# Attention context ahead of the turned probabilities, and the exponent ahead of their copies

**Profiler page.** How to read it: one execution, slowest core, us unless ns; L and a number is a source line. 1 busy time by engine, 2 the same in 40 slices (tenths; PEclk the granted TensorE clock), 3 DMA queues, 4 the chain that set the end, 5 groups by cost and what they waited for, 6 DMA issues and landing times. The chain is left out here.

```text
span 2646.0 us, 38312 instructions
## 1 busy us (share of the span) xinstructions
PE 2432.4 (92%) x13376; PEld 1953.0 (74%) x13376; DVE 1561.4 (59%) x3293; ACT 1274.0 (48%) x2111; POOL 1116.6 (42%) x1504
## 2 busy tenths in 40 slices
PE   6989999999999999999999999999999999999944
PEld 5777778787777868777787877778787877778733
DVE  2465756657575655757566565756656575755611
ACT  2435363635546364554636354463635445363620
POOL 2112534435363444535344453535444353534442
PEclk8999999999999999999999999999999999999967
DMA  4623344353424434342433434253343424343131
GB/s 131 197 85 73 93 115 121 106 129 109 106 76 122 118 108 122 110 115 66 130 114 110 119 109 118 65 136 112 109 120 107 120 87 113 105 114 101 40 81 48
DMA packets 185573, 281.70 MB, mean 106 GB/s; under 512 B 30639, under 2 KB 101423, under 8 KB 184359
## 3 DMA queue, kind: packets, MB, share of 16 engines
q1 hardware_dynamic: 164423, 252.40, 30.2%
q0 software_dynamic: 20960, 26.85, 7.6%
HBM read 184.59 MB, written 161.68 MB: 131 GB/s over the span
## 5 line engine op out<-in xcount | busy, mean ns | idle before, releaser
L1023 PE MATMUL dense<-w_g,x2T 128*128 128x512 f32 x1536 | 389.9, 404 | 59.8 <-DVE x2T L1441 43.8
L650 POOL TENSOR_SCALAR vep<-mv 128x1 f32<-128x1 f32 (+1 forms) x262 | 50.8, 194 | 828.9 <-DVE mv L1314 819.0
L1023 PEld LDWEIGHTS dense<-w_g,x2T 128*128 128x128 f32 x1536 | 288.9, 192 | 142.9 <-issue 53.1
L1023 PE MATMUL dense<-xT,w_q 128*128 128x512 f32 x1536 | 385.8, 400 | 3.4 <-ACT q_phase L873 1.9
L1023 PE MATMUL dense<-w_v,xT 128*128 128x512 f32 x1536 | 375.0, 397 | 12.0 <-ACT v_rows L914 12.0
L1023 PEld LDWEIGHTS dense<-w_v,xT 128*128 128x128 f32 x1536 | 281.8, 188 | 71.8 <-ACT v_rows L914 15.3
L1023 PEld LDWEIGHTS dense<-xT,w_q 128*128 128x128 f32 x1536 | 280.2, 189 | 67.1 <-ACT q_phase L873 8.1
L682 POOL DMA_INDIRECT x_rows<-q_phase,sidx x128 | 200.7, 1568 | 296.6 <-ACT q_phase L873 153.6
L1023 PE MATMUL dense<-xT,w_k 128*128 128x512 f32 x1152 | 288.4, 399 | 19.9 <-DVE dtmp L1425 19.9
L1023 PEld LDWEIGHTS dense<-xT,w_k 128*128 128x128 f32 x1152 | 210.7, 190 | 77.6 <-DVE dtmp L1425 34.8
L1553 DVE SCALAR_TENSOR_TENSOR k_pairs<-dense,bk_c,k_pairs 64x512 fp32r<-64x512 f32 x192 | 143.9, 750 | 169.4 <-ACT k_pairs L941 167.0
(11 more groups left out here) (123 smaller groups left out, 4277.3 us busy)
## 6 DMA issues: line engine op xcount, KB each, us to landing
stage<-in_x SPq DMA_DIRECT2D x128, 256.0 KB, 2.9
q_rows<-q_phase SPq DMA_DIRECT2D x128, 256.0 KB, 2.4
x<-x_rows SPq DMA_DIRECT2D x128, 256.0 KB, 2.8
out<-x SPq DMA_DIRECT2D x128, 256.0 KB, 2.0
prob<-x_rows SPq DMA_DIRECT2D x64, 256.0 KB, 3.1
q_phase<-x_rows SPq DMA_DIRECT2D x64, 256.0 KB, 2.7
row_b<-x_rows SPq DMA_DIRECT2D x16, 256.0 KB, 6.2
zero_rows<-x SPq DMA_DIRECT2D x2, 1024.0 KB, 6.1
```

Of the source, the lines that this page charges most:

```text
L1023: m = mm(dst, l, r, start=(n == 0), stop=(n == len(todo) - 1))
```

**Timings so far.**

| | before |
|---|---|
| median of 3 runs | 2651.41 us (2647.06 to 2654.91) |
| profiled execution, its own time | 2647.77 us |
| its span | 2646.0 us |
| PE busy | 2432.4 us (92%) |
| DVE busy | 1561.4 us (59%) |
| ACT busy | 1274.0 us (48%) |
| POOL busy | 1116.6 us (42%) |
| granted TensorE clock, mean | 0.98 |

**Computes.**

```python
def attn(x, Wq, bq, Wk, bk, Wv, bv, Wo, bo, idx_k):
    Q, K, V = ((x @ W.T + b) for each, split into heads)
    scores = jnp.einsum('bhld,bhud->bhlu', Q, K[:, :, idx_k, :]) * scale
    M = scores.max(-1) - scores.mean(-1)
    _, top_idx = jax.lax.top_k(M, u)
    Q_top = jnp.take_along_axis(Q, top_idx[..., None], axis=2)
    attn = jax.nn.softmax(jnp.einsum('bhud,bhld->bhul', Q_top, K) * scale, axis=-1)
    ctx_top = jnp.einsum('bhul,bhld->bhud', attn, V)
    ctx = broadcast(V.mean(axis=2)); ctx = ctx.at[bidx, hidx, top_idx].set(ctx_top)
    return ctx @ Wo.T + bo

x = x + attn(layernorm(x), ...)
x = x + real(ifft(fft(layernorm(x)) @ w)) + bias
```

**Patch.** On TensorE, in each pass the context of pair p - 1 now comes ahead of the turns of pair p, and the row projection of pair p - 2 directly behind those turns, ahead of the query turn and the turns of the next batch's x. On ScalarE the exponent of pair p + 1 now comes ahead of the copies of the turned weights of pair p. In pass 7 the order of context and turns was this one already, and there is no further exponent. No instruction is added or taken away, and the two rings keep their order of use.

```diff
--- before.py
+++ after.py
@@ -976,9 +976,9 @@
                 pT_out(0)
                 left_hi(4)
                 for p in range(1, NP_):
-                    pT_out(p)
                     if p < LAST_P:
                         exps(p + 1)
+                    pT_out(p)
                     if p + 3 < NP_:
                         qt_out(p + 3)
                     if not last:
@@ -1271,17 +1271,15 @@
                 for p in range(1, NP_):
                     if p < LAST_P:
                         qk(p + 1)
-                        p_turn(p)
                     pv(i, p - 1, Dn("pv", p - 1))
-                    if p == LAST_P:
-                        p_turn(p)
+                    p_turn(p)
+                    if p >= 2:
+                        project_rows(i, p - 2, Dn("r", p - 2))
                     if p + 3 < NP_:
                         qt_turn(p + 3)
                     if not last:
                         for n in NEXT_AT.get(p, ()):
                             next_turn(n)
-                    if p >= 2:
-                        project_rows(i, p - 2, Dn("r", p - 2))
                     for n in KEYS_AT.get(p, ()):
                         k_proj(n)
                     if p == LAST_P:
```

**Outcome.** Run time went up by 7.0%.

The changed kernel takes 2837.8 us (median of 4 runs, 2835.26 to 2839.31) against 2651.9 us before (four runs): the ratio is 1.0699, 95% interval [1.0682, 1.0717]. It is 186 us slower. The page of the kernel after opens as follows; of its second part, the 40 slices, one line is shown.

What follows compares the result with a forecast made beforehand. TensorE, busy 92% of the span, was taken to bound the pair loop; net losses of about 7 us a batch, 112 us over 16, taken as 105 us, gave 2756 us, range 2715 to 2790 us.

Steps and rivals of the forecast that it cites:

- The wait for the freed bank: Small turn waits for first copy behind exponent: 1.4 us each in passes 1 and 2, 1.75 in 3, 2.3 in 4.
- The step that failed: Key matmuls of pass 3 and Fourier matmuls of pass 4 start later but keep their durations; no added time counted.
- The gain of 0.4 us in pass 7: Pass 7, with no exponent behind it, gains 0.4 us a batch.
- The other side: Earlier context and row projection leave the bank free when the small turn comes; about 2620 us; chance of faster 0.06.

**Why the prediction was wrong in size and right in direction.**

**Main cause.** ScalarE's half of the change makes the whole loss. The copies of the turned weights stand behind the next pair's exponent, the exponent starts only when VectorE's row maximum is ready, and TensorE's next small turn needs the bank that the first copy frees. With ScalarE's order put back and TensorE's new order kept (context ahead of the turns, row projection directly behind them), the kernel took 2648.1 us, equal to before (ratio 0.9983 to 1.0002); with ScalarE's half alone it took 2952.0 us. The loss has two parts. In the profiled executions, 191.5 us apart, TensorE is idle for 105.4 us more, and its matmuls, the same 13376, take 86.1 us more at a lower clock behind the waits. With matmuls of no use put into the waits of passes 2 to 4, the busy time without them was back at 2433.6 us, against 2432.4 before, and the kernel took 2764.3 us in place of 2837.8.

**The wait for the freed bank: right in place, nearly right in size.** The forecast had the small turn wait for the copy behind the exponent, in the main in passes 1 to 4, and counted about 105 us. The trace after has 119.0 us of waits at the query turn and 20.5 us at the next batch's x turn, longest 2.1 us, where before it was 11.9 us in all; the 38.1 us of waits for the context bank and for x2T are gone. That makes 89.5 us. Pass by pass, from the first score matmul of a pass to its key matmuls, a middle batch has 1.04 us more in pass 1 and 1.39 us in pass 2 (forecast 1.4 each). With the waits filled, and so at full clock, it has 1.53 us more in pass 3 (6.30 against 4.77; forecast 1.75) and, to the Fourier matmuls, 2.13 us in pass 4 (7.04 against 4.91; forecast 2.3). That TensorE's idle time grew by 105.4 us, nearly the 105 us of the forecast, is in part luck: 13.9 us of it are waits at the start of the batches (below), which the forecast did not have.

**The step that failed: that matmuls behind a wait take what they took before.** The forecast moved the start of the key matmuls of pass 3 by 1.75 us and of the Fourier matmuls of pass 4 by 2.3 us, and left their durations at 3.02 us. Behind 2.06 us without work the twelve key matmuls took 4.59 us at a granted clock of 0.62, and the Fourier ones 3.88 us. Over the launch TensorE was busy for 86.1 us more with the same 13376 matmuls. That term stood at nothing in the sum, and it took the result past the range (2715 to 2790 us): with the waits filled, 73.5 us of it were gone, and the 2764.3 us that were left lie inside the range. The Trainium skill, page "TensorE: Matmul & The Clock Gate", section "Part 1: The HAM clock gate", has the clock at two levels, 1.2 and 2.4 GHz, with the lower one the default and activity releasing it. The traces agree: 0.62 in the stretch of the slow key matmuls is a mix of both levels (0.5 and 1.00); with ScalarE's half alone, 0.55 in the row projection and key matmuls behind a 3.08 us wait is nearly all of it at the lower one; and with the wait filled the stretch of the key matmuls has 1.00.

**The small terms.** A wait at the start of the next batch was not foreseen: the query projection's second bank is freed by the copy of the last rows, which waits for the scatter chain; it rose from 1.9 to 15.8 us in all, 0.87 us a batch. The gain of 0.4 us in pass 7 was forecast as kept. In the middle batch passes 6 and 7, up to the next batch's first query projection, took 0.30 us less (18.19 against 18.49), but the new wait behind them took more than that back.

**The other side, and why it does not hold.** The forecast named 2620 us if the bank were free when the small turn comes. With TensorE's half alone the bank is nearly free (8.3 us of waits for the copies), and still the kernel is no faster. The waits for the context bank stayed at 15.7 of 24.5 us: in VectorE's order the reading of that bank stands behind the next row maximum, however early the context is ready. What the loop gained was given back at the batch's end. In one middle batch the stretch from the first score matmuls of the loop to the first query projection of the next batch took 55.36 us in place of 56.90 (954.49 to 1009.85 against 951.96 to 1008.86). Behind it the second query projection waited 1.60 us for the copy of the last rows, and the next batch's loop began 153.43 us behind this one's, before 153.50. Over the launch that wait rose from 1.9 to 16.9 us. No run took the scatter chain away, so that it is the whole cause of the missing gain is read and not tested.

**What to carry to other kernels.**

When an order is changed on an engine that is not the bottleneck, follow each buffer that it frees to the next instruction of the bottleneck engine that needs it, and price the wait with the new predecessor's start and length, here a row maximum and 1.11 us of exponent. Where the bottleneck is TensorE, price also the matmuls behind the wait: read from the trace, over all batches and not one, how often waits of that length are followed by slower ones. A gain inside a loop counts only if what comes behind the loop does not wait for a chain that the loop leaves as slow as it was.

**What the hardware showed that was not expected.**

In a loop in which TensorE is otherwise busy, single waits of about 2 us were mostly followed by slow matmuls, and waits of 1.44 us mostly not. Neither held each time, as four places of the kernel after show:

```profile
853.83 0.30 PE L1232 MATMUL turn<-cst,qx 90*128 90x90 f32 x1 [1.44 <-ACT pT L964]
853.91 4.58 PE L1023 MATMUL dense<-xT,w_k 128*128 128x512 f32 x12
...
1019.25 0.30 PE L1232 MATMUL turn<-cst,qx 90*128 90x90 f32 x1 [1.44 <-ACT pT L964]
1019.34 2.99 PE L1023 MATMUL dense<-xT,w_k 128*128 128x512 f32 x12
...
1028.38 0.30 PE L1232 MATMUL turn<-cst,qx 90*128 90x90 f32 x1 [2.06 <-ACT pT L964]
1028.46 4.59 PE L1023 MATMUL dense<-xT,w_k 128*128 128x512 f32 x12
...
1689.20 0.30 PE L1232 MATMUL turn<-cst,qx 90*128 90x90 f32 x1 [2.06 <-ACT pT L964]
1689.29 3.02 PE L1023 MATMUL dense<-xT,w_k 128*128 128x512 f32 x12
```

Over the whole trace, 15 of the 16 waits ahead of the key matmuls of pass 1 are 1.44 or 1.45 us long; behind 14 of them the twelve matmuls took 2.99 to 3.02 us, behind one 4.58. The 32 waits of passes 2 and 3 are 1.73 to 2.10 us long; behind 28 of them the twelve took 4.23 to 5.47 us, behind four 3.02. So the cost of a wait is not proportional to its length, and its length alone does not fix it: in the batch that begins at 1014 us, 1.44 us without work cost 1.44 us, and 2.06 us cost 3.63 us (2.06 + 1.57). What else decides it no run here shows. With ScalarE's half alone, behind 3.07 us without work, the three matmuls of a row projection and twelve key matmuls together lost 2.9 us (1.58 + 5.31 against 0.94 + 3.02). Useless matmuls in the waits of passes 2 to 4 paid for themselves: 336 of them made the launch 73.5 us shorter.
